# Delta rule: the values turned by transposes inside the accumulating product, the state kept negated

## What was changed

The values come into the accumulating bank by a transpose (without a negative identity), and the keys' product is added to it. So that the sum is v - k·S, the state `st` is kept with the other sign: kb_t is copied out with the factor -1, and aq, by which the outputs are formed, too. The outputs then have the other sign, which the scale `rms` takes back. The residual's copy needs no factor any more. The tile `neg_i` is gone.

```diff
-        ident_q, neg_i, eps = s.sb("ident_q", [P, QW]), s.sb("neg_i", [P, P]), s.sb("eps", [P, 2])
+        ident_q, eps = s.sb("ident_q", [P, QW]), s.sb("eps", [P, 2])
...
-                        pool.tensor_copy(cols(aq[quad(d), l.p, :])[:, :, quad(d)], cols(la[quad(d), NS, :])).then_inc(m["asm"], 1)
+                        pool.tensor_scalar(cols(aq[quad(d), l.p, :])[:, :, quad(d)], cols(la[quad(d), NS, :]), -1.0, None, ALU.mult).then_inc(m["asm"], 1)
...
-                    mm = pe.matmul(X2[:, 0:P], v[:, r.p, chunk(c)], neg_i[:], start=True, stop=(c == 0))
+                    mm = pe.transpose(X2[:, 0:P], v[:, r.p, chunk(c)], ident[:])
                     if c:
-                        mm = pe.matmul(X2[:, 0:P], kq[:, r.p, 0, chunk(c)], st[:, c % 2, :], start=False, stop=True)
+                        mm = pe.matmul(X2[:, 0:P], kq[:, r.p, 0, chunk(c)], st[:, c % 2, :], start=False, stop=True, skip_group_check=True)
...
-                                       X0[quad(d), QW:2 * QW].rearrange("z (c k) -> z c k", c=NC), ACT.Copy).then_inc(m["l5_set"], 1)
+                                       X0[quad(d), QW:2 * QW].rearrange("z (c k) -> z c k", c=NC), ACT.Copy, scale=-1.0).then_inc(m["l5_set"], 1)
...
-                                   X0[0:64, QW:2 * QW].rearrange("z (c k) -> z c k", c=HC), ACT.Copy).then_inc(m["l6_set"], 1)
+                                   X0[0:64, QW:2 * QW].rearrange("z (c k) -> z c k", c=HC), ACT.Copy, scale=-1.0).then_inc(m["l6_set"], 1)
...
-                    act.activation(kb_t[:, half(i)], PB[i][:], ACT.Copy).then_inc(m["kbt_set"], 1)
+                    act.activation(kb_t[:, half(i)], PB[i][:], ACT.Copy, scale=-1.0).then_inc(m["kbt_set"], 1)
...
-                    act.activation(rr[:], X2[:, 0:P], ACT.Copy, scale=-1.0).then_inc(m["rr_set"], 1)
+                    act.activation(rr[:], X2[:, 0:P], ACT.Copy).then_inc(m["rr_set"], 1)
...
-                dve.tensor_scalar(rms[:], rms[:], 0.5 * float(K_D) ** -0.5, None, ALU.mult).then_inc(m["const_v"], 1)
+                dve.tensor_scalar(rms[:], rms[:], -0.5 * float(K_D) ** -0.5, None, ALU.mult).then_inc(m["const_v"], 1)
```

More of the change, by code:

```diff
@@ L40 @@
 MC_CONST = 10 + 1 + 1 + 2 + 6
-KC_CONST = 5 * 7 + 8 + 1 + 5 + 1 + 3
+KC_CONST = 5 * 7 + 8 + 5 + 1 + 3
 E_N, E_G, E_K, E_H, E_CAP = 32, 8, 4, 128, 128
@@ L1574, in _ @@
                         pool.wait_ge(m["const"], c.up())
-                alone(pool)
-                pool.tensor_scalar(neg_i[:], ident[:], -1.0, None, ALU.mult).then_inc(m["const"], 1)
-                pool.wait_ge(m["const"], c.up())
                 for tile in (la, inv, aq, t64, parts):
```

## The program it belongs to

```python
def step(Sst, inp):
    qt, kt, vt, gt, bt = inp
    Sst = Sst * jnp.exp(gt)[..., :, None]
    err = vt - jnp.einsum('bhk,bhkv->bhv', kt, Sst)
    Sst = Sst + bt[..., None, None] * kt[..., :, None] * err[..., None, :]
    ot = jnp.einsum('bhk,bhkv->bhv', qt, Sst)
    return (Sst, ot)
...
normed = attn * jax.lax.rsqrt(jnp.mean(attn * attn, axis=-1, keepdims=True) + EPS_RMS) * rms_scale
out = (normed * jax.nn.sigmoid(gate)).reshape(b, s, -1)
```

## The kernel as it stood

| what | before |
|---|---|
| median of 3 runs | 6168.15 us (6167.98 to 6175.29) |
| the profiled execution | 6174.54 us, span 6172.8 us |
| TensorE busy | 5095.3 us (83%) |
| VectorE busy | 4282.0 us (69%) |
| ScalarE busy | 3580.2 us (58%) |
| GpSimd busy | 3455.2 us (56%) |
| granted TensorE clock, mean | 0.914 of full speed |

### Its profile

One profiled execution on the slowest core, in us unless ns is written; L12 is line 12 of the kernel. 1 busy time (PEld: TensorE's weight loads), 2 busy tenths in 40 slices (PEclk: granted clock), 3 DMA queues, 4 the chain that ended last, 5 costly groups with the idle time before them and its releaser, 6 DMA issues. The chain is left out here.

```text
span 6172.8 us, 226252 instructions
## 1 busy us (share of the span) xinstructions
PE 5095.3 (83%) x93045; PEld 3164.8 (51%) x93069; DVE 4282.0 (69%) x5477; ACT 3580.2 (58%) x5722; POOL 3455.2 (56%) x2696
## 2 busy tenths in 40 slices
PE   4785888887488999989888889888888998988780
PEld 1332444444155656556555556655555665556560
DVE  5565767665377777778777877877777787877340
ACT  3564555555366666667666666666666666666220
POOL 2346666565365656556665656656665666656143
PEclk6897888888799999999999999999999999999795
DMA  1000000000100000000000000000000000000132
GB/s 48 1 1 12 13 12 14 12 14 6 54 15 13 15 12 15 18 12 15 13 15 12 13 22 12 15 13 15 11 13 22 12 15 12 13 14 7 67 111 30
DMA packets 129822, 116.64 MB, mean 19 GB/s; under 512 B 15216, under 2 KB 122128, under 8 KB 127760
## 3 DMA queue, kind: packets, MB, share of 16 engines
q1 hardware_dynamic: 122640, 92.64, 4.8%
q0 software_dynamic: 6144, 8.92, 0.8%
HBM read 83.92 MB, written 17.60 MB: 16 GB/s over the span
## 5 line engine op out<-in xcount | busy, mean ns | idle before, releaser
L1621 POOL TENSOR_TENSOR kda_kb<-kda_kb,kda_pr 128x512 f32<-128x512 f32 x384 | 478.0, 1245 | 702.1 <-PE kda_bank L1849 482.9
L2568 DVE TENSOR_TENSOR kda_kq<-kda_kq,kda_pr 128x1024 f32<-128x1024 f32 x384 | 655.3, 1707 | 1.7 <-PE kda_bank L1849 0.7
L1633 POOL TENSOR_TENSOR kda_kraw<-kda_kraw,kda_tq 128x1024 f32<-128x1024 f32 x192 | 575.6, 2998 | 54.3 <-ACT kda_tq L2169 54.0
L1627 POOL TENSOR_TENSOR kda_v<-kda_v,kda_tq 128x1024 f32<-128x1024 f32 x192 | 513.7, 2675 | 112.4 <-ACT kda_tq L2154 112.4
L673 POOL TENSOR_TENSOR ssm_wg<-ssm_wg,ssm_gm 128x512 f32<-128x512 f32 x256 | 350.9, 1391 | 305.9 <-ACT ssm_wg L1068 305.6
L1948 PE MATMUL kda_bank<-kda_neg_i,kda_v 128*128 128x128 f32 x1024 | 234.9, 313 | 245.7 <-DVE kda_st L2598 160.3
L2320 ACT ACTIVATE kda_rr<-kda_bank 128x128 f32<-128x128 f32 x512 | 140.7, 275 | 428.9 <-PE kda_bank L1950 427.3
L1948 PEld LDWEIGHTS kda_bank<-kda_neg_i,kda_v 128*128 128x128 f32 x1024 | 178.2, 197 | 408.0 <-issue 305.2
L2586 DVE COPY kda_uu<-kda_bank 128x128 f32<-128x128 f32 x512 | 144.3, 282 | 259.1 <-PE kda_bank L1959 257.5
L1849 PEld LDWEIGHTS kda_bank<-kda_kq,kda_kb 128*32 128x32 f32 x20480 | 214.2, 111 | 173.6 <-issue 153.9
L1819 PE MATMUL kda_bank<-kda_gate,kda_w_o 128*128 128x512 f32 x512 | 296.3, 663 | 4.5 <-DVE kda_gate L2609 3.7
(11 more groups left out here) (428 smaller groups left out, 15250.8 us busy)
## 6 DMA issues: line engine op xcount, KB each, us to landing
kda_w_qk<-in_k_wq SPq DMA_DIRECT2D x64, 128.0 KB, 2.3
kda_w_qk<-in_k_wk SPq DMA_DIRECT2D x64, 128.0 KB, 2.2
kda_w_v<-in_k_wv SPq DMA_DIRECT2D x64, 128.0 KB, 2.1
kda_w_o<-in_k_wo SPq DMA_DIRECT2D x64, 128.0 KB, 2.1
ssm_w_in<-in_m_win SPq DMA_DIRECT2D x32, 192.0 KB, 2.7
kda_xnb<-normed SPq DMA_DIRECT2D x5, 1024.0 KB, 5.3
net_res<-in_x SPq DMA_DIRECT2D x1, 4096.0 KB, 12.6
normed<-first_xn SPq DMA_DIRECT2D x1, 4096.0 KB, 11.3
```

The source lines that it names most:

```text
L1621: pool.tensor_tensor(side, side, prods(l, k)[:, :, 1:2].broadcast_to([P, n, hh]), ALU.mult).then_inc(m["kbs"], 1)
L1627: pool.tensor_tensor(v[:, l.p, :], v[:, l.p, :], tq[:, (i - 1) % 2, :], ALU.add).then_inc(m["v_add"], 1)
L1633: pool.tensor_tensor(kraw[:, 1, :], kraw[:, 1, :], tq[:, (i - 1) % 2, :], ALU.add).then_inc(m["q_add"], 1)
L2568: dve.tensor_tensor(side, side, prods(l, k)[:, :, 0:1].unsqueeze(1).broadcast_to([P, 2, n, hh]), ALU.mult).then_inc(m["sc"], 1)
```

## Measured

Run time went up by 3.5%.

The changed kernel took 6382.72 us, median of 4 runs (6379.51 to 6395.01), against 6168.06 us before: 214.66 us slower, ratio 1.0349, 95% interval 1.0331 to 1.0367. The forecast of slower held; the time lies 133 us above the range.

A forecast was written before the change was run, and what follows sets the result against it. TensorE was taken to set the delta stage's pace, with GpSimd's multiplications on the path: 1.4 - 0.1 - 0.66 = 0.6 us a head, 41 us over 64 heads, a third swallowed, about 27 us slower: 6195 us, range 6125 to 6250.

The forecast's parts named there:

- 0.6 us a head: Delta stage: net growth per head turn, 1.4 - 0.1 - 0.66, giving 41 us over 64 heads.
- the size of the multiplications: GpSimd's four copies into aq, made multiplications by -1: 0.7 to 2.2 us more a head, estimate 1.4.
- the third: Waits for the carried state in the next turn should swallow a third of the 41 us, leaving about 27 us.
- TensorE sets the pace: Delta stage, 64 head turns of about 63 us: TensorE stands almost only where it waits for the carried state.
- the transposes save at most 58 us: TensorE, 512 transpose records for 1024 product records: about 0.9 us saved a head, over 64 heads at most 58 us.
- only two thirds of the saving would come through: If a multiplication costs what a copy does, some two thirds of the transposes' 58 us come through.
- the multiplications lie on the path: GpSimd works without a gap from level 5; its last kb product ends 0.1 us before TensorE's transposes that need it.
- GpSimd's lead: GpSimd's last product on kb ends only 0.1 us before TensorE begins the transposes; taken off the growth per head.
- the saving that reaches GpSimd's chain: Six of the eight residuals precede level 5, so 0.66 us a head of the saving moves GpSimd's chain forward.
- the saving and the loss are terms of opposite sign: Sum per head: GpSimd's multiplications add 1.4 us, TensorE's transposes take off 0.66 us.
- The way to the other side: GpSimd: 562 ns is a first-use figure, the multiplication costs a copy's time; about 6130 us; faster by over 0.2%: 0.36.

## Review

### Why the prediction was wrong in size

The main cause: GpSimd's four multiplications per head stand right ahead of the product on kb that TensorE's transposes of kb wait for. TensorE waited 136.1 us there (1.7 us before), in 60 of 64 turns, and behind each of these waits its granted clock fell to half: the mean of the next 8 us was 0.50 to 0.64. With the multiplications moved behind that product, and nothing else altered, the kernel took 6129.85 us on a chip where the kernel before takes 6193.19 us: the loss of 3.5% became a gain of 0.9%.

The prediction summed 0.6 us a head to 41 us, took a third off, and came to 27 us slower. Measured were 214.66 us. Of the difference, the size of the multiplications and the third account for some 60 us, and a term that the sum did not have, the clock, for some 127 us.

Point by point:

- **That TensorE sets the pace and that the transposes save at most 58 us: right, and nearly all of it came.** With the multiplications made copies again, the kernel gained 56.5 us. The guess that only two thirds of the saving would come through was too low. That TensorE stands almost only for the carried state was read too strongly: of the 423 us that it stood in the delta stage of the kernel before (4040 - 3617.07), 160.8 were such waits.
- **That the multiplications lie on the path, as GpSimd works without a gap between level 5 and the transposes of kb: right.** The multiplication put alone into the kernel before cost 158 us (6351.31 us against 6193.19 us).
- **That four multiplications take 1.4 us more a head than four copies: too small.** The group's mean went from 792 to 1338 ns, 4 x 0.546 = 2.18 us a head, the upper end of the 0.7 to 2.2 us that the prediction allowed. The least that one multiplication took, 837 ns (a copy: 390 ns), lies within the 562 to 950 ns assumed. But both were compared undisturbed, and in the stage they are not: in one turn they took 0.84, 1.69, 1.18 and 1.93 us.
- **That a third of the delay would be swallowed by waits for the state in the next turn: wrong.** The prediction's own sum with the measured growth, 2.18 - 0.1 (GpSimd's lead) - 0.66 (the saving that reaches GpSimd's chain) = 1.42 us a head, is 91 us over 64 heads. The runs bear this out: with nine useless products put into TensorE's wait, so that the clock held, it was kept from the transposes for 150.7 us (147.5 of useless products, 3.2 of waits); less the 56.5 us that the transposes gain, 94 us should be lost, and that kernel was slower than the kernel before by 86 us (6278.89 - 6193.19). Nearly the whole delay arrived.
- **The step that was missing: the clock.** The prediction priced the wait as time and nothing else. With TensorE kept busy in the wait the ratio was 1.0143, without 1.0349, each against the kernel before on the same chip: about 127 us, more than half of the loss. The Trainium skill, "TensorE: Matmul & The Clock Gate", section "Why this matters for your kernels", warns of idle gaps between bursts of matmuls that drop the clock. The trace agrees in kind, with 1.00 before a gap of 2.34 us and 0.50 behind it, but this gap is shorter than those warned of, and the measurement decides.
- **That the saving and the loss are terms of opposite sign: only half right.** The two changes together lost more (1.0349) than the multiplication alone (1.0264), although the transposes alone gain 0.9%. The multiplications took longer beside the transposes (1338 against 1098 ns), and TensorE's wait was longer (136.1 against 90.1 us), though in one turn of each kernel TensorE was ready as long behind GpSimd's first multiplication (4.93 and 4.88 us). The fourth multiplication of a head makes most of it (1789 against 847 ns): in these turns it begins 0.05 us behind a VectorE operation that reads two tiles with the transposes, and 0.10 us ahead of it without them. That this order is the cause fits the rows, but no run changed it alone. The prediction had no such term.
- **The way to the other side, that 562 ns was a first-use figure and the multiplication costs what the copy does, was not so:** no multiplication took less than 837 ns.

### What to carry to other kernels

When an operation grows on an engine that another one waits for, price the growth as it runs in that stage, beside the neighbours it will have there; then look at what the waiting engine does in the gap, for waits of TensorE of some two microseconds (136.1 us in all) cost nearly as much again here, some 127 us, in the work that followed at half clock. The parts of a change measured apart need not add up: here a shift of 0.15 us between two engines went with a multiplication twice as long. Before giving up a change that loses, ask whether the operation that grew must stand ahead of the one that is awaited: here its order alone made a loss of 3.5% into a gain of 0.9%.

### What the runs showed of the hardware that was not expected

- On GpSimd, a multiplication by a constant of 32x256 f32 took at least 837 ns where a copy of the same shape took 390 ns. Factors in ScalarE's copies out of PSUM cost nothing that shows: the copies into kb_t took 593 ns in both traces.
- The same multiplication took between 837 and 1934 ns in one kernel, and the trace tells the two kinds apart. Of the 256 in the delta stage of the changed kernel, 178 began while a VectorE operation of 128x1024 with two tiles read (kda_raw and kda_kraw) was running, and took 1179 to 1934 ns; the other 78 took 837 to 882 ns, also the 62 of them in whose time such an operation began. The Trainium skill, "GPSIMD Engine Reference", section "Specifications", says that GpSimd shares its ways into SBUF with VectorE. The rows fit it; no run changed that VectorE operation alone.
- Behind a wait of 2.34 us TensorE ran at 0.50 of full clock for 7.6 us and at 0.52 for 6 more, in the second of which it was busy throughout; in other turns the clock came back sooner (0.57 for 8 us, then full). Nine useless products of 0.26 us a piece (147.5 us over 576 of them, busy 2.3 us in each turn) brought the mean of the clock in the delta stage back to 0.97 (0.92 without them, 0.96 in the kernel before).
